# Spread matrices made on VectorE from a small pattern, inputs packed with their weights, and new instruction orders

## What was changed

The 0/1 matrices are no longer loaded. A pattern of 136 bf16 values per row (35 KB) is loaded, and VectorE multiplies two broadcast views of it, in two instructions (7 and 6 of the 13 matrices), ahead of its first rotation. The first half of the input and the key weights come in one transfer of 256 KB on ScalarE's queue, the second half and the query weights in another of 256 KB on SyncE's. The lists of TensorE, ScalarE, VectorE and GpSimd are new, and two of eight scalings of expert outputs are done by ScalarE instead of four.

```diff
-            sp.dma_start(wk_sb[:, :, :], w_k.rearrange("j d o -> d j o")).then_inc(wk_loaded, 16)
-            sp.dma_start(xt[:, 2 * P:], x_t[:, 2 * P:]).then_inc(xt_rest_loaded, 16)
-            sp.dma_start(wq_sb[:, :, :], w_q.rearrange("j d o -> d j o")).then_inc(wq_loaded, 16)
-            sp.dma_start(spread_sb[:, 0:KINDS - ODD, :], spread[:, 0:KINDS - ODD].bitcast(BF16))\
-              .then_inc(spread_loaded, 16)
+            sp.dma_start(pattern_sb[:, :], pattern.bitcast(BF16)).then_inc(pattern_loaded, 16)
+            sp.dma_start(xw[:, 1, :], second).then_inc(second_loaded, 16)
             sp.dma_start(post_sb[:, :], post).then_inc(post_loaded, 16)
-            sp.dma_start(spread_sb[:, KINDS - ODD:, :], spread[:, KINDS - ODD:].bitcast(BF16)).then_inc(odd_loaded, 16)
...
-            act.dma_start(xt[:, COLS[0]], x_t[:, COLS[0]]).then_inc(xt_loaded, 16)
+            act.dma_start(xw[:, 0, :], first).then_inc(first_loaded, 16)
...
-                pe.wait_ge(wk_loaded, 16)
-                for h, loaded in enumerate((xt_loaded, xt_rest_loaded)):
+                for h, loaded in enumerate((first_loaded, second_loaded)):
...
-                pe.wait_ge(wq_loaded, 16)
...
-                pe.wait_ge(spread_loaded, 16)
+                pe.wait_ge(spread_made, 2)
...
-                pe.wait_ge(odd_loaded, 16)
...
+            def spread_kinds(a):
+
+                kinds = (slice(0, 7), slice(7, KINDS))[a]
+                n = kinds.stop - kinds.start
+                shape = [P, n, 2 * HEAD, SLOTS]
+                dve.wait_ge(pattern_loaded, 16)
+                rows = pattern_sb[:, 2 * HEAD * a:2 * HEAD * (a + 1)].unsqueeze(1).unsqueeze(3).to_broadcast(shape)
+                slots = pattern_sb[:, 4 * HEAD:].rearrange("p (k s) -> p k s", s=SLOTS)[:, kinds]
+                nc.vector.tensor_tensor(spread_sb[:, kinds, :].rearrange("p k (g s) -> p k g s", s=SLOTS), rows,
+                                        slots.unsqueeze(2).to_broadcast(shape), ALU.mult).then_inc(spread_made, 1)
...
+            spread_kinds(0)
+            spread_kinds(1)
             turn_key(0)
...
-            pool.wait_ge(spread_loaded, 16)
+            pool.wait_ge(second_loaded, 16)
             pool.dma_start(wv_sb[:, :], w_v).then_inc(wv_loaded, 16)
...
-SCALED = ((1, 0), (2, 0), (2, 1), (3, 0))
+SCALED = ((2, 0), (3, 1))
```

The lists at the start and at the end of TensorE's order, and GpSimd's end:

```diff
 PE_ORDER = """
-kz.3 ma.0 mb.0 kz.2 ma.1 mb.1 pl.0 qr.0 ma.2 mb.2 wc.0 ma.3 mb.3 ko.0 kz.2 ma.4
-mb.4 kz.1 qr.1 ma.5 mb.5 nt.0 kl.0 ma.6 mb.6 nt.1 qp.0 ma.7 mb.7 ex.0 ex.1 vp.0
+kz.2 ma.0 mb.0 kz.1 ma.1 mb.1 kz.2 pl.0 ma.2 mb.2 qr.0 ma.3 mb.3 wc.0 fl.3 ko.0
+kz.2 nt.0 ma.4 mb.4 kl.0 qr.1 nt.1 ma.5 mb.5 ma.6 mb.6 qp.0 ma.7 mb.7 ex.0 ex.1
...
-ex.63 u0.1 pv.14 cc.2 pv.15 u1.1 u2.2 u1.2 u0.2 ct.2 ga.2 cc.3 ct.3 y0.1 ga.3 u1.3
-u2.3 y1.1 u0.3 y0.2 y1.2 ys.1 ys.2 ys.3 y0.3 y1.3 su.3
+ex.63 u0.1 pv.14 ga.1 pv.15 u2.1 u2.2 u0.2 u1.1 u1.2 ct.2 cc.3 ga.2 ct.3 u0.3 ga.3
+y0.1 u1.3 u2.3 y1.1 y0.2 y1.2 ys.1 y0.3 ys.2 y1.3 ys.3 su.3
...
 POOL_ORDER = """
...
-gd.2 e1.3 pw.3 s2.2 sf.2 pa.2 sq.3 ff.2 gd.3 z4.1 s2.3 z2.1 sf.3 z1.1 z4.2 z0.1
-z2.2 z1.2 z0.2 v2.1 p2.1 v2.2 p2.2 v2.3 p2.3
+pw.2 sq.2 pw.3 s2.2 e1.3 sq.3 sf.2 gd.3 pa.2 s2.3 ff.2 sf.3 z4.1 z2.1 z4.2 z1.1
+z2.2 z0.1 z1.2 z0.2 v2.1 p2.1 v2.2 p2.2 v2.3 p2.3
```

More of the change, by code:

```diff
@@ L75 @@
-u2.3 y1.1 u0.3 y0.2 y1.2 ys.1 ys.2 ys.3 y0.3 y1.3 su.3
+kz.2 ma.0 mb.0 kz.1 ma.1 mb.1 kz.2 pl.0 ma.2 mb.2 qr.0 ma.3 mb.3 wc.0 fl.3 ko.0
+kz.2 nt.0 ma.4 mb.4 kl.0 qr.1 nt.1 ma.5 mb.5 ma.6 mb.6 qp.0 ma.7 mb.7 ex.0 ex.1
+vp.0 ma.8 mb.8 ex.2 ex.3 ma.9 mb.9 nt.2 ma.10 mb.10 ex.4 ex.5 ma.11 mb.11 ex.6 pv.0
+ex.7 ma.12 mb.12 ex.8 ma.13 mb.13 ex.9 nt.3 pv.1 ex.10 ex.11 ma.14 mb.14 ma.15 mb.15 ex.12
+ex.13 pv.2 ex.14 ex.15 nt.4 ex.16 ma.16 mb.16 ma.17 mb.17 ex.17 pv.3 ex.18 ex.19 ma.18 mb.18
+ex.20 ma.19 mb.19 ex.21 ex.22 ma.20 mb.20 ex.23 pv.4 ma.21 mb.21 ex.24 ex.25 pv.5 nt.5 ex.26
@@ new lines @@
+ex.27 ma.22 mb.22 cc.0 ma.23 mb.23 ex.28 ex.29 ct.0 ma.24 mb.24 ex.30 u1.0 pv.6 ma.25 ex.31
+ex.32 mb.25 nt.6 ma.26 mb.26 ex.33 ga.0 ma.27 mb.27 ex.34 ex.35 pv.7 ex.36 ex.37 ma.28 mb.28
+ma.29 mb.29 u2.0 ex.38 pv.8 nt.7 ma.30 ex.39 ex.40 mb.30 u0.0 ma.31 mb.31 ex.41 pv.9 nt.8
+ex.42 ex.43 ex.44 ex.45 ys.0 ex.46 ex.47 y0.0 pv.10 ex.48 ex.49 ex.50 ex.51 y1.0 pv.11 nt.9
+ex.52 ex.53 ex.54 ex.55 pv.12 cc.1 ex.56 ex.57 ex.58 ex.59 cc.2 pv.13 ct.1 ex.60 ex.61 ex.62
+ex.63 u0.1 pv.14 ga.1 pv.15 u2.1 u2.2 u0.2 u1.1 u1.2 ct.2 cc.3 ga.2 ct.3 u0.3 ga.3
@@ L83 @@
-cv.1 pp.52 cd.1 pp.54 pp.56 pp.58 sr.1 gx.1 pp.60 pp.62 q0.1 cv.2 r1.1 r1.2 cd.2 q1.1
-sr.2 gx.2 cb.3 cd.3 s0.1 sr.3 r1.3 gx.3 r0.3 s0.2 s1.2 q0.3 q1.3 s0.3
+qa.0 qa.1 ke.1 ke.2 ke.3 qa.2 qa.3 wt.0 oe.0 oe.1 nr.0 oe.2 oe.3 nr.1 qe.0 qe.1
+qe.2 pr.0 pr.1 qe.3 vt.0 pr.2 nr.2 pr.3 pr.4 pr.5 pr.6 pr.7 pr.8 pr.9 nr.3 pr.10
+pr.11 pr.12 pr.13 pr.14 pr.15 pr.16 pr.17 nr.4 pr.18 pr.19 pr.20 pr.21 pr.22 pr.23 pr.24 pr.25
+nr.5 pr.26 pr.27 cv.0 pr.28 cd.0 pr.29 pr.30 r1.0 pr.31 nr.6 pr.32 pr.33 sr.0 pr.34 pr.35
@@ L85 @@
+gx.0 pr.36 pr.37 r2.0 pr.38 nr.7 pr.39 r0.0 pp.40 nr.8 pp.42 pp.44 pp.46 pp.48 pp.50 nr.9
+pp.52 pp.54 cv.1 pp.56 pp.58 cd.1 pp.60 pp.62 sr.1 gx.1 r2.1 r2.2 r1.1 q2.2 cd.2 q2.1
+cb.3 sr.2 cd.3 gx.2 r0.3 sr.3 q0.3 gx.3 r2.3 r1.3 q2.3 s0.2 q1.3 s1.3
 """
@@ L90 @@
 DVE_ORDER = """
[L91 to L97, removed]
+rm.0 rm.1 rm.2 hi.0 qm.0 lo.0 rm.3 hi.1 lo.1 rm.4 qm.1 rm.5 rm.6 rm.7 rm.8 rm.9
+rm.10 rm.11 rm.12 rm.13 rm.14 rm.15 rm.16 rm.17 rm.18 t1.0 rm.19 rc.0 rm.20 t2.0 rm.21 rm.22
+rm.23 va.0 rm.24 rm.25 rm.26 rm.27 t1.1 rm.28 rm.29 si.0 rm.30 rm.31 q0.0 tp.0 rc.1 ba.0
+ix.0 oa.1 pk.0 t2.1 pa.0 s0.0 s1.0 t1.2 rc.2 oa.2 ob.2 t2.2 b2.0 a2.0 cv.2 no.0
+va.1 r0.1 q0.1 t1.3 si.1 rc.3 bi.1 r0.2 tp.1 t2.3 ix.1 r1.2 pk.1 va.2 q1.1 q1.2
+ca.3 va.3 gd.2 si.2 bi.2 tp.2 s0.1 ix.2 pk.2 si.3 s1.1 bi.3 tp.3 s1.2 ix.3 ba.1
+pk.3 ba.2 pa.3 ff.3 ba.3 s0.3 b2.1 a2.1 b2.2 a2.2 b2.3 no.1 a2.3 no.2 no.3
 """
@@ L100 @@
 ng.0 ic.0 xa.0 xp.0 xb.0 xq.0 xc.0 xa.1 xp.1 xb.1 xq.1 xs.0 hi.2 xs.1 lo.2 xc.1
-hi.3 lo.3 hi.4 lo.4 hi.5 ob.0 oa.0 lo.5 cb.0 hi.6 lo.6 e1.0 pw.0 q0.0 q1.0 hi.7
-q2.0 lo.7 sq.0 gd.0 hi.8 lo.8 hi.9 bi.0 lo.9 s2.0 ob.1 sf.0 z4.0 z2.0 ob.2 z1.0
-cb.1 z0.0 e1.1 pw.1 v2.0 p2.0 sq.1 s2.1 sf.1 cb.2 oa.3 ob.3 q2.2 pw.2 e1.2 sq.2
-gd.2 e1.3 pw.3 s2.2 sf.2 pa.2 sq.3 ff.2 gd.3 z4.1 s2.3 z2.1 sf.3 z1.1 z4.2 z0.1
-z2.2 z1.2 z0.2 v2.1 p2.1 v2.2 p2.2 v2.3 p2.3
+hi.3 lo.3 hi.4 lo.4 hi.5 oa.0 lo.5 ob.0 cb.0 hi.6 lo.6 pw.0 e1.0 q1.0 sq.0 gd.0
+hi.7 lo.7 q2.0 hi.8 bi.0 s2.0 lo.8 sf.0 hi.9 lo.9 ob.1 ff.0 z4.0 z2.0 z1.0 z0.0
+cb.1 v2.0 p2.0 cb.2 e1.1 pw.1 sq.1 gd.1 s2.1 oa.3 sf.1 ob.3 q0.2 pa.1 ff.1 e1.2
+pw.2 sq.2 pw.3 s2.2 e1.3 sq.3 sf.2 gd.3 pa.2 s2.3 ff.2 sf.3 z4.1 z2.1 z4.2 z1.1
+z2.2 z0.1 z1.2 z0.2 v2.1 p2.1 v2.2 p2.2 v2.3 p2.3
 """
@@ L163, in group_of, with build_layer @@
     return next(g for g, (first, n) in enumerate(GROUPS) if first <= step < first + n)
-def build_layer(nc, x_t, tab, spread, w_k, w_q, w_v, post, up_main, up_tail, down_main, down_tail, out):
+def build_layer(nc, first, second, tab, pattern, w_v, post, up_main, up_tail, down_main, down_tail, out):
     with ExitStack() as ctx:
@@ L186, in build_layer @@
         pv_ps = BANK["pv"]
-        xt = sb("xt", [P, SEQ])
+        xw = sb("xw", [P, 2, 4 * P])
+        wk_sb, wq_sb = (xw[:, h, 2 * P:].rearrange("p (j o) -> p j o", j=2) for h in range(2))
         tab_sb = sb("tab_sb", [P, SEQ + 2 * P], BF16)
         spread_sb = sb("spread_sb", [P, KINDS, P], BF16)
-        wk_sb = sb("wk_sb", [P, 2, DIM])
-        wq_sb = sb("wq_sb", [P, 2, DIM])
+        pattern_sb = sb("pattern_sb", [P, 2 * 2 * HEAD + KINDS * SLOTS], BF16)
         wv_sb = sb("wv_sb", [P, DIM])
@@ L262, in build_layer @@
         y_out = sb("y_out", [P, CHUNKS, DIM])
-        xt_loaded, xt_rest_loaded, tab_loaded, wk_loaded, wq_loaded, wv_loaded, post_loaded, expert_loaded, spread_loaded = (
-            sem(f"{n}_loaded") for n in ("xt", "xt_rest", "tab", "wk", "wq", "wv", "post", "expert", "spread"))
-        odd_loaded = sem("odd_loaded")
+        first_loaded, second_loaded, tab_loaded, wv_loaded, post_loaded, expert_loaded, pattern_loaded = (
+            sem(f"{n}_loaded") for n in ("first", "second", "tab", "wv", "post", "expert", "pattern"))
+        spread_made = sem("spread_made")
         warm_set, tab_set, fixed_set, v_set, half_set, dnt_set = (
@@ L308, in build_layer, with x_cols @@
             sem(n) for n in ("sum_filled", "stats_done", "aggr_done", "eps_done", "veps2_done", "rstd2_done", "stored"))
+        def x_cols(at, n):
+            return xw[:, at // (2 * P), at % (2 * P):at % (2 * P) + n]
         def bank(c, stage):
@@ L392, in projections @@
                         m = mm(max_ps[:, 2 * h, 2 * P * j:2 * P * (j + 1)], wk_sb[:, j, :],
-                               xt[:, 2 * P * h:2 * P * (h + 1)], start=True, stop=True)
+                               x_cols(2 * P * h, 2 * P), start=True, stop=True)
                     m.then_inc(proj_filled, 1)
-                pe.wait_ge(wq_loaded, 16)
                 for j in range(2):
```

(33 more changed lines are left out.)

## What the kernel has to compute

```python
# x: (8, 512, 128), one sequence of 512 rows for each core; 16 heads of 8
q, k, v = proj(x, Wq), proj(x, Wk), proj(x, Wv)
q = q * cos + rotate_half(q) * sin           # rotary positions
k = k * cos + rotate_half(k) * sin
attn = softmax(einsum('bhsd,bhtd->bhst', q, k) / scale)   # scale = 8 ** -0.5
x = layernorm(x + (attn @ v) @ Wo.T)
# 8 experts of width 176, the top 2 of each row by sigmoid gate + bias, and a shared one
routed = sum_e relu(score_e * x @ up_e.T) ** 2 @ down_e.T # bf16 products
out = layernorm(x + routed + relu(x @ sh_up.T) ** 2 @ sh_down.T)
```

## The kernel as it stood

| | before |
|---|---|
| time, median of 3 (lowest to highest) | 91.75 us (91.39 to 92.19) |
| the profiled execution's own time | 92.59 us |
| its span, slowest core (all cores) | 90.8 us (88.5 to 90.8) |
| granted TensorE clock, mean of each core | 0.984 to 0.992 |
| TensorE matmul busy | 76.5 us, 84% |
| VectorE busy | 66.8 us, 74% |
| ScalarE busy | 60.6 us, 67% |
| GpSimd busy | 41.1 us, 45% |

### Profiler output for the unedited kernel

The page is one execution under the profiler, slowest core; times in us unless marked ns, Lnnn a source line. Parts: engine busy times, 40 slices in busy tenths (PEclk is TensorE's granted clock), DMA queues, the critical chain, the costliest instruction groups (busy, mean ns, idle before and its releaser), DMA issues.

```text
span 90.8 us, 2927 instructions; the slowest of 8 cores (88.5 to 90.8 us)
## 1 busy us (share of the span) xinstructions
PE 76.5 (84%) x1151; PEld 50.5 (56%) x1152; DVE 66.8 (74%) x136; ACT 60.6 (67%) x131; POOL 41.1 (45%) x105
## 2 busy tenths in 40 slices
PE   5894998999898798697998999899999989988400
PEld 2282432434466465455665768787767857866300
DVE  4207666999959979499998999873674687876661
ACT  4331329354598676976697989896998975996500
POOL 7400592161870100101218376212974258899880
PEclk9999999999999999999999999999999999999995
DMA  1777049900000563000000000000001000000001
GB/s 9 212 154 247 25 37 164 160 7 0 2 0 10 77 97 62 7 5 0 7 2 0 9 4 0 10 1 7 0 0 34 2 0 7 0 0 0 0 29 58
DMA packets 4100, 3.28 MB, mean 36 GB/s; under 512 B 968, under 2 KB 3560, under 8 KB 4088
## 3 DMA queue, kind: packets, MB, share of 16 engines
q1 hardware_dynamic: 3064, 2.16, 10.7%
q0 software_dynamic: 880, 0.82, 6.3%
q10 hardware_dynamic: 144, 0.13, 0.4%
HBM read 3.04 MB, written 0.26 MB: 36 GB/s over the span
## 4 chain that ended last, share of the span: by engine, by line
PE 49%; POOL 12%; ACT 11%; DVE 11%; DMA 7%; issue 5%; SPq 1%; POOLq 1%; DVEq 0%
PE aux_ps L582 17%; PE exp_ps L564 11%; DMA wq_sb<-in_w_q 7%; ACT probs L756 7%; PE max_ps L537 6%; DVE negmax L874 5%; POOL sum L1163 3%; ACT kq_op L700 2%; PE max_ps L564 2%; PE aux_ps L633 2%; POOL sum L1168 2%; POOL sh_hid L1131 1%; POOL rstd L1089 1%; DVE relu_bf L879 1%; POOL rstd L1147 1%
## 5 line engine op out<-in xcount | busy, mean ns | idle before, releaser
L874 DVE TENSOR_REDUCE negmax<-max_ps 128x2 f32<-128x1024 f32 x32 | 37.5, 1214 | 4.4 <-PE max_ps L537 4.2
L756 ACT ACTIVATE probs<-exp_ps 128x512 f32<-128x512 f32 x40 | 22.5, 597 | 4.7 <-PE exp_ps L564 4.4
L582 PE MATMUL aux_ps<-probs,v_op 128*32 128x128 f32 x512 | 17.3, 276 | 0.0
L564 PE MATMUL exp_ps<-kq_op 64*128 64x128 bf16 x208 | 14.3, 218 | 3.4 <-ACT probs L756 3.1
L537 PE MATMUL max_ps<-kq_op 64*128 64x512 bf16 x64 | 14.1, 381 | 0.6 <-ACT kq_op L700 0.2
L564 PEld LDWEIGHTS exp_ps<-kq_op 64*128 64x128 bf16 x208 | 9.2, 94 | 9.0 <-issue 5.2
L582 PEld LDWEIGHTS aux_ps<-probs,v_op 128*32 128x32 f32 x512 | 13.0, 109 | 1.9 <-ACT probs L756 0.3
L1076 POOL CAST negpart<-negmax 128x8 bf16<-128x8 f32 (+1 forms) x8 | 1.5, 188 | 18.3 <-DVE negmax L874 18.3
L804 ACT ACTIVATE probs<-exp_ps 128x1024 f32<-128x1024 f32 x6 | 6.1, 1024 | 1.7 <-issue 1.1
L537 PEld LDWEIGHTS max_ps<-kq_op 64*128 64x128 bf16 x64 | 4.1, 93 | 4.4 <-issue 1.9
L804 ACT ACTIVATE probs<-max_ps 128x1024 f32<-128x1024 f32 x6 | 6.1, 1021 | 0.0
(11 more groups left out here) (215 smaller groups left out, 169.9 us busy)
## 6 DMA issues: line engine op xcount, KB each, us to landing
kq_op<-parts_q SPq DMA_DIRECT2D x8, 64.0 KB, 2.4
post_sb<-in_post SPq DMA_DIRECT2D x1, 460.0 KB, 7.5
spread_sb<-in_spread SPq DMA_DIRECT2D x1, 320.0 KB, 6.9
upm<-in_up_main POOLq DMA_DIRECT2D x1, 256.0 KB, 4.8
dnm<-in_down_main POOLq DMA_DIRECT2D x1, 256.0 KB, 5.7
out_y<-y_out SPq DMA_DIRECT2D x4, 64.0 KB, 1.5
xt<-in_x_t ACTq DMA_DIRECT2D x1, 128.0 KB, 3.1
wk_sb<-in_w_k SPq DMA_DIRECT2D x1, 128.0 KB, 3.0
```

The source lines that it names most:

```text
L564: m = mm(BANK[exp_bank(e)][:, P * t:P * (t + 1)], kq_op[rows, j, P * t:P * (t + 1)], kq_op[rows, j, SEQ + P * c:SEQ + P * (c + 1)], start= ...
L582: m = mm(pv_ps[rows:rows + VCOLS, P * a:P * (a + 1)], v_op[:, t, 2 * pair_of(a, i) + w, :], probs[:, q % RING, j, P * t:P * (t + 1)], star ...
L756: nc.scalar.activation(probs[:, q % RING, e % 4, :], BANK[exp_bank(e)], ACT.Exp, scale=SCALE)\
L874: nc.vector.tensor_reduce(negmax[:, n, :], max_ps[:, 2 * (n % 2):2 * (n % 2) + 2, :], AX.X, ALU.max, negate=True).then_inc(max_taken, 1)
```

## Measured

Slower: a run takes 0.93% more time than it did.

The kernel became slower by 0.9%: 92.66 us (92.40 to 93.06, 4 runs) against 91.72 us for the kernel before (91.39 to 92.19, 4 runs), ratio 1.0093 with a 95% interval of 1.0052 to 1.0133. The profiled executions say nothing of this when only their slowest cores are read: 90.8 us before and 90.7 us after.

The account below looks back on a forecast made before the run. The prediction took the start to be bounded by waits running through the query weights' transfer. It summed 91.75 - 1.0 + 0.2 = 90.95, said as 90.9 us, with a range of 89.3 to 92.4 us.

Parts of the forecast that it names:

- TensorE's wait of 1.29 us for the query weights: At the start, ahead of the query projection: taken as on the path; its removal was to save 1.0 us.
- The product: VectorE's making of the spread matrices at the start: 2.0 us of work in idle time, counted as 0 to 0.3 us.
- The second transfer, twice as large: Second input half with the query weights, at the start: may land at 6 to 7 us, giving back 0.2 us.
- The strongest way to the other side: Second transfer lands after 7.5 us, second key projection slips, new orders add VectorE waits: 93.0 us; slower by over 1%: 0.18.
- The new orders: Instruction lists of the engines: said only to move pieces of the tail, counted as 0, uncertainty about 1 us.
- The tail: End of the kernel: the new orders only move its pieces, counted as 0 with about 1 us of uncertainty.
- The middle: Stretch between start and tail: said to be dense on TensorE and to pass an earlier start on.

## Afterwards

### Why the prediction was wrong

The main cause of the measured outcome: the new instruction orders cost 0.8 to 0.9 us, and the rest of the change gave nothing that can be measured. With all old orders in the changed kernel the time was 91.86 us, with all new orders in the kernel before it was 92.77 us, against 91.84 us before and 92.66 us after. Most of it sits in the first five steps of attention: with the turn of the next queries, their projection and the product of the output weights moved ahead again there and three filler matmuls out, and everything else new, the kernel took 91.82 us. By the distances in the traces, 0.7 of the 1.0 us behind the first row maximum were lost by the ninth, and 0.3 us behind it.

- **The prediction took TensorE's wait of 1.29 us for the query weights as on the path, and counted 1.0 us off.** This step failed, though the arithmetic was right for the core it was read from: there the query's rotation started at 9.5 us, and on the slowest core after at 8.6. But the profile shows the slowest core of one execution of 92.59 us, above the timed runs that stood beside it (91.39 to 92.19 us). On three cores of the same execution TensorE did not wait for these weights at all, and in an execution of the old transfers with the new orders it waited on one core of eight, for 0.2 us. The median start of the query's rotation went from 8.00 to 8.38 us, later, not earlier. With the inputs packed and the old orders the time was 91.79 us with the spread matrices loaded and 91.86 us with them made on VectorE, against 91.84 us: no gain is seen, and the lower end of the better run's interval (ratio 0.9951) leaves room for 0.45 us at most, not for 1.0.
- **The product was to take 2.0 us of idle VectorE, 0 to 0.3 us of it on the path.** Right in size: 1.96 us busy, estimated from the us per column of a product and a sum. With the old orders it held the first rotation back on three cores of eight, by 0.2 to 0.3 us, as it started only at 4.0 to 5.0 us, when the pattern was there. In the time the runs do not resolve it (91.86 us with the product, 91.79 us with the matrices loaded). The sum of the forecast left this term out; with its middle, 0.15 us, it would have come to 91.1 us.
- **The second transfer, twice as large, was to land at 6 to 7 us and give back 0.2 us.** It landed at 4.9 to 6.5 us, with a median of 5.4. The traffic taken away is not what brought it in early: with the 416 KB of matrices loaded behind it again it took 3.3 to 4.5 us from issue to landing, with them made on VectorE and the same old orders 3.0 to 4.6 us. The strongest way to the other side began with its landing after 7.5 us, which did not happen, so its 93.0 us came close to the measured 92.7 by luck. Waits from the new orders were part of that way too, but they arose with the old transfers as well (92.77 us).
- **The new orders were said only to move pieces of the tail, and counted as 0, with 1 us of uncertainty.** This is the step that decided the sign. The change moved words in the head too. Between the first and the fifth row maximum they cost 1.26 us, 0.53 of which came back by the ninth. The placement of the odd keys, 32-row matmuls by TensorE ahead of the fifth score, takes four PSUM banks together. The new lists put the turn of the next queries behind the third maximum, and the product of the output weights behind the fourth score, and each empties one of these banks late. The placement started 4.00 us behind the first maximum instead of 2.98 in the median, and VectorE, which sets the pace there with 1.2 us per maximum, stood idle for 0.96 us ahead of the fifth on core 4.
- **The tail**, where the prediction did look, went from 17.90 to 18.62 us, but the stretch ahead of it fell from 25.07 to 24.49 us: work was moved over the border, and the two nearly cancel.
- **The middle was said to be dense on TensorE and to pass an earlier start on.** Right: with the lists up to the sixth row maximum put back alone, the distance from the first maximum to the end fell by 0.77 us, and the time by 0.55 us.

Why taking out one cause at a time showed so little: three things were ready within 0.3 us of each other ahead of that placement (ScalarE's copy of the product of the output weights at 3.74 us behind the first maximum, the query turn at 3.89, the end of the fillers' issue at about 4.0). Without the fillers alone nothing moved (92.66 us), with the query turn ahead again as well 0.26 us came (92.40 us), and only with the product of the output weights ahead of the fourth score again came the rest (91.82 us). The words were put back in this one sequence; no run has the product of the output weights alone back. The wait that a profile names is the last of several; the second to last may be just behind it.

In the profiles of the kernels run here the start of the first row maximum differed between cores by 0.6 to 2.1 us, and the way from there to the end by no more than 0.2 us. What stays open is why the query weights landed between 6.0 and 8.7 us on the cores of one execution. They are not the whole of the spread either: the first rotation, which needs only the key weights and the first half of the input, started between 5.36 and 6.74 us there. The Trainium skill (DMA: Bandwidth & Descriptors, Latency and other measured facts) has the access latency of HBM at 0.2 us on average and 2 us under high load. The spread seen here is of that order, and no run tells whether that is its cause. That the new middle and end by themselves cost 0.3 us is read from distances only; the times of the two runs that have them without the late placement (92.11 and 91.82 us, with the same distance to the end) lie as far apart as the effect.

### What to carry to other kernels

Before a wait on an input is counted as a gain, look at the same wait on all cores and compare the profiled execution's time with the timed runs: here the slowest core of an execution above the timed runs showed 1.3 us, and three other cores nothing. When an instruction order is changed, walk through the first steps as carefully as the last, and for each group that takes several buffers at once list when each is emptied; here two words, each moved behind one more row maximum of 1.2 us, started a placement 1.0 us later, and with three fillers taken out beside them they gave back 0.84 us. Measure new orders in the old kernel by themselves before they are credited to, or hidden by, a change of data movement.

### What the runs showed of the hardware

One of VectorE's smallest instructions took five times as long beside GpSimd. In the timeline of the kernel after, core 4, an addition of 8 columns took 0.88 us while GpSimd added 512:

```profile
81.69 1.15 POOL L1174 TENSOR_TENSOR sum<-scaled 128x512 f32<-128x512 bf16 x1
...
81.98 0.88 DVE L970 TENSOR_TENSOR picked<-pick 128x8 f32<-128x8 f32 x1
```

In the kernel before, core 0, the same line took 0.17 us for another chunk, with GpSimd idle:

```profile
71.74 0.17 DVE L961 TENSOR_TENSOR picked<-pick 128x8 f32<-128x8 f32 x1
```

The slow one ended at 82.86 us, GpSimd's at 82.84 us. The kernel before has such a pair on core 4: a comparison of 16 columns, 0.17 us on core 0, took 0.35 us and ended at 80.51 us, and GpSimd's addition beside it at 80.48 us. The Trainium skill (SBUF — State Buffer, SBUF: two separate sides) says that a VectorE instruction with two SBUF inputs and a GpSimd instruction that reads SBUF lock a shared pair of ports against each other for a whole instruction, so that the later one waits; by that rule, the trace agrees. No run here took it apart, and the outcome does not hang on it.
